# The edge loop's source one-hots: built by GpSimd instead of the vector engine

## The edit

POOL gets a walk of its own over the batch table (the `Place` registers) and makes `src_hot`: it copies the four source columns of the next visit into a buffer of the slot, then makes four one-hots with one tensor-scalar each, after the slot's `counts_full`. DVE keeps the one-hots of keys and places and no longer makes `src_hot`, which was one tensor-tensor of 128 x 500. PE waits for POOL's `src_ready` between the sums and the counts matmuls. POOL's scale and shift of the first norm moves into the rounds 1 to 10 of this walk, behind the source one-hots of slot 0.

```diff
--- before.py
+++ after.py
@@ -172,6 +172,7 @@
         sums = [slot_view(XR, 4480, 128, s) for s in range(SLOTS)]
         keys = [slot_view(XR, 4864, 8, s) for s in range(SLOTS)]
 
+        src_columns = [slot_view(XR, 4888, GROUP, s) for s in range(SLOTS)]
         NT = TABLE * GROUP
         idx = W[:, 6144:6144 + 2 * NT].bitcast(I32)
         quot = view(W, 6848, P, NT)
@@ -351,6 +352,8 @@
         converted = {n: sem(f"converted_by_{n}") for n in ("act", "dve", "pool")}
         var_ready, inv_std_ready = sem("var_ready"), sem("inv_std_ready")
         bmB_ready = sem("bmB_ready")
+        sources_ready, src_ready = sem("sources_ready"), [sem(f"source_hots{s}") for s in range(SLOTS)]
+        columns_ready = [sem(f"source_columns{s}") for s in range(SLOTS)]
         gelu_done, beta_added = sem("gelu_done"), sem("beta_added")
         degrees_known, bias_parts, own_ready = sem("degrees_known"), sem("bias_parts"), sem("own_ready")
         side_full, side_copied = sem("side_full"), sem("side_copied")
@@ -649,8 +652,38 @@
                 pl.wait_ge(inv_std_ready, norm_number[name, t] + 1)
                 pl.tensor_scalar(ln_nb[:, t:t + 1], ln_mv[:, t, 0:1], ln_rs[:, t:t + 1], -1.0, ALU.mult, ALU.mult).then_inc(shift_ready, 1)
 
-            for t in range(TILES):
-                scale_and_shift("h0", t)
+            n_rounds = rounds(pl)
+            pl.wait_ge(sources_ready, 1)
+            place = Place(pl)
+
+            def source_columns(s, i):
+
+                if not (isinstance(i, int) and i == 0):
+                    pl.wait_ge(src_ready[s], i)
+                    pl.sem_inc(passed, 1)
+                pl.tensor_copy(src_columns[s], src_rem[:, bass.ds(place.at() * GROUP, GROUP)]).then_inc(columns_ready[s], 1)
+                place.advance()
+
+            def source_hots(s, i):
+
+                pl.wait_ge(counts_full[s], i + 1)
+                pl.wait_ge(columns_ready[s], i + 1)
+                pl.sem_inc(passed, 1)
+                for j in range(GROUP):
+                    hot = pl.tensor_scalar(src_hot[s][:, j, :], iota_src, src_columns[s][:, j:j + 1], None, ALU.is_equal)
+                hot.then_inc(src_ready[s], 1)
+
+            source_columns(0, 0)
+            for i in range(SIDE):
+                for s in range(SLOTS):
+                    source_columns((s + 1) % SLOTS, i + (s + 1) // SLOTS)
+                    source_hots(s, i)
+                    if s == 0 and 1 <= i <= TILES:
+                        scale_and_shift("h0", i - 1)
+            with pl.Fori(SIDE, n_rounds) as i:
+                for s in range(SLOTS):
+                    source_columns((s + 1) % SLOTS, i + (s + 1) // SLOTS)
+                    source_hots(s, i)
 
             pl.wait_ge(counts_safe, 1)
             for s in range(TILES):
@@ -965,8 +998,8 @@
             nc.vector.tensor_reduce(b_max, by_batch(dst_f), AX, ALU.max).then_inc(tables, 1)
             chain(nc.vector.tensor_scalar(quot, src_f, 1.0 / TP, 0.5 / TP - 0.5, ALU.mult, ALU.add))
             chain(nc.vector.tensor_scalar(quot, quot, TO_INT, TO_INT, ALU.add, ALU.subtract))
-            did(nc.vector.scalar_tensor_tensor(out=src_rem, in0=quot, scalar=-float(TP), in1=src_f,
-                                               op0=ALU.mult, op1=ALU.add))
+            nc.vector.scalar_tensor_tensor(out=src_rem, in0=quot, scalar=-float(TP), in1=src_f,
+                                               op0=ALU.mult, op1=ALU.add).then_inc(sources_ready, 1)
             did(nc.vector.tensor_scalar(key_all[:, :, 0:GROUP], by_batch(quot), float(QSTEP), None, ALU.mult))
             low, high, span = stat[:, 1:2], small[0:TABLE, 73:74], small[0:TABLE, 14:15]
             ve.wait_ge(table_T, 1)
@@ -1000,9 +1033,6 @@
                 ve.wait_ge(counts_full[s], i + 1)
                 nc.vector.tensor_scalar(keys[s], key_all[:, bass.ds(b, 1), :].rearrange("p b j -> p (b j)"),
                                         step_base[:, bass.ds(step, 1)], None, ALU.subtract).then_inc(keys_ready[s], 1)
-                nc.vector.tensor_tensor(src_hot[s], iota_src.unsqueeze(1).broadcast_to([P, GROUP, TP]),
-                                        src_rem[:, bass.ds(b * GROUP, GROUP)].unsqueeze(2).broadcast_to([P, GROUP, TP]),
-                                        ALU.is_equal)
                 ve.wait_ge(keys_ready[s], i + 1)
                 for j in range(GROUP):
                     nc.vector.tensor_scalar(key_hot[s][:, j, :], iota_key, keys[s][:, j:j + 1], None, ALU.is_equal)
@@ -1433,6 +1463,7 @@
                                               edge_rows[s][:, j * D + f * P:j * D + (f + 1) * P], start=(j == 0),
                                               stop=(j == GROUP - 1), tile_position=(0, HOT * f))
                 mm.then_inc(sums_full[s], 1)
+                pe.wait_ge(src_ready[s], i + 1)
                 for j in range(GROUP):
                     mm = nc.tensor.matmul(psum[SLOTS + s][0:TP, 0:TILES * WIN], src_hot[s][:, j, :], key_hot[s][:, j, :],
                                           start=(j == 0), stop=(j == GROUP - 1))
```

## What the kernel has to compute

```python
# first graph layer: both terms of agg are sums over the edges of a node
msg = node_tokens[head] + relation_tokens          # relation_tokens: (41250, 512)
msg = msg @ Wm.T + bm
agg = segment_sum(msg, tail, num_segments=1250)
agg = agg / maximum(deg, 1.0)[:, None]
# second graph layer, the same edges
agg = segment_sum(x[src], dst, num_segments=1250)
```

## The kernel as it stood

| | before |
|---|---|
| median of 3 runs | 878.88 us (875.17 to 883.96) |
| the profiled execution, its own time | 871.05 us |
| span of its profile | 869.3 us |
| PE busy in the span | 720.7 us (83%) |
| DVE busy | 494.1 us (57%) |
| POOL busy | 234.9 us (27%) |
| HBM read | 131.05 MB |
| `src_hot` on DVE (L1003) | 82 times, 55.6 us, 678 ns each |
| `key_hot` on DVE (L1008) | 328 times, 83.5 us, 317 ns each |
| attribute rows, issue to landing | 6.3 and 6.5 us median |

### One profiled run, no edit

The page is one execution under the profiler, slowest core; times in us unless marked ns, Lnnn a source line. Parts: engine busy times, 40 slices in busy tenths (PEclk is TensorE's granted clock), DMA queues, the critical chain, the costliest instruction groups (busy, mean ns, idle before and its releaser), DMA issues.

```text
span 869.3 us, 14794 instructions
## 1 busy us (share of the span) xinstructions
PE 720.7 (83%) x5068; PEld 453.8 (52%) x5068; DVE 494.1 (57%) x1433; ACT 190.1 (22%) x355; POOL 234.9 (27%) x275
## 2 busy tenths in 40 slices
PE   2288999999978996886399992899999999698864
PEld 1155555555546783455355551788555555454421
DVE  6198997999889214986433334960232021611978
ACT  6012322111112100322011100431243121442103
POOL 3010010000004667421245532360000000210897
PEclk9599999999999999896599997899999999899788
DMA  8899998999997000324347765440600000400003
GB/s 216 292 347 373 370 363 324 381 391 408 363 350 196 10 1 1 95 71 132 125 147 240 245 212 151 122 195 30 262 0 1 0 1 0 197 1 1 0 1 118
DMA packets 31136, 146.29 MB, mean 168 GB/s; under 512 B 4130, under 2 KB 4380, under 8 KB 19795
## 3 DMA queue, kind: packets, MB, share of 16 engines
q1 hardware_dynamic: 27219, 132.71, 43.3%
q0 software_dynamic: 3840, 12.59, 3.8%
HBM read 131.05 MB, written 14.23 MB: 167 GB/s over the span
## 4 chain that ended last, share of the span: by engine, by line
PE 58%; DVE 15%; DMA 13%; POOL 6%; issue 4%; ACT 2%; POOLq 1%; SPq 0%; DVEq 0%; ACTq 0%
PE psum L1381 16%; PE psum L1432 7%; DMA X<-in_edge_attr 7%; PE psum L1515 6%; DMA spare<-in_edge_attr 5%; PE psum L1643 5%; PE psum L1654 4%; DVE late L1329 4%; PE psum L1421 4%; PE psum L1704 4%; PE psum L1437 2%; DVE ln_st L941 2%; POOL W L672 2%; DVE X L1273 1%; PE psum L1595 1%
## 5 line engine op out<-in xcount | busy, mean ns | idle before, releaser
L644 POOL TENSOR_TENSOR ln_rs<-ln_ve,small 125x1 f32<-125x1 f32 x60 | 45.0, 749 | 186.4 <-DVE ln_ve L943 184.6
L1432 PE MATMUL psum<-X 128*32 128x128 f32 x1728 | 61.8, 286 | 35.8 <-DMA X<-in_edge_attr 23.7
L1008 DVE TENSOR_SCALAR spare<-U,X 128x200 bf16<-128x200 f32 x328 | 83.5, 317 | 0.0
L1432 PEld LDWEIGHTS psum<-X 128*32 128x32 f32 x1728 | 46.9, 114 | 56.4 <-DMA X<-in_edge_attr 34.4
L1515 PE MATMUL psum<-AT,hi 125*128 125x500 f32 (+1 forms) x240 | 56.1, 369 | 21.3 <-ACT hi L784 17.8
L1381 PE MATMUL psum<-HT,W 128*128 128x417 f32 (+1 forms) x192 | 67.3, 512 | 0.0
L776 ACT ACTIVATE X<-psum 128x128 f32<-128x128 f32 x81 | 22.4, 277 | 193.2 <-PE psum L1432 193.2
L1381 PE MATMUL psum<-HT,late 128*128 128x417 f32 (+1 forms) x144 | 57.4, 555 | 3.2 <-DVE late L1329 2.2
L1515 PEld LDWEIGHTS psum<-AT,hi 125*128 125x128 f32 x240 | 41.4, 198 | 30.3 <-ACT hi L784 20.3
L1003 DVE TENSOR_TENSOR spare<-U 128x500 bf16<-128x500 f32 x82 | 55.6, 678 | 0.9 <-issue 0.9
L1515 PE MATMUL psum<-AT,lo 125*128 125x500 f32 (+1 forms) x240 | 54.6, 364 | 0.2 <-DVE lo L1066 0.2
(11 more groups left out here) (256 smaller groups left out, 1307.8 us busy)
## 6 DMA issues: line engine op xcount, KB each, us to landing
X<-in_edge_attr SPq DMA_DIRECT2D x54, 1024.0 KB, 6.3
spare<-in_edge_attr SPq DMA_DIRECT2D x27, 1024.0 KB, 6.5
picked_rows<-H SPq DMA_DIRECT2D x10, 448.0 KB
W<-in_moe_w SPq DMA_DIRECT2D x8, 512.0 KB, 7.3
W<-in_w SPq DMA_DIRECT2D x2, 2048.0 KB, 10.6
late<-in_tv_w SPq DMA_DIRECT2D x1, 4096.0 KB, 14.8
W<-in_tv_w SPq DMA_DIRECT2D x1, 4096.0 KB, 12.8
U<-expert_rows SPq DMA_DIRECT2D x9, 448.0 KB
```

The source lines that it names most:

```text
L644: pl.tensor_tensor(o, v, minus_half[0:v.shape[0], :], ALU.pow).then_inc(inv_std_ready, 1)
L1008: nc.vector.tensor_scalar(key_hot[s][:, j, :], iota_key, keys[s][:, j:j + 1], None, ALU.is_equal)
L1432: mm = nc.tensor.matmul(psum[s][HOT * f:HOT * (f + 1), 0:P], dst_hot[s][:, j, :], edge_rows[s][:, j * D + f * P:j * D + (f + 1) * P], star ...
```

## Expected

The prediction took DMA and DVE as almost equally full, with the DMA limiting any gain once DVE was relieved. About +6 us later visits, +15 us early rounds, less 3 us DVE waits gave about +18 us: 896 us, range 862 to 935.

## On the chip

Change in run time: +1.1%.

The changed kernel takes 888.02 us (median of 14 runs, 885.76 to 895.19); the kernel before took 879.83 us in the same comparison (14 runs, 874.67 to 883.96). The ratio formed by the comparison is 1.0114, 95% interval 1.0091 to 1.0138: slower by about 1%, 8 us by the medians and 10 us by the ratio. (The ratio is formed from the runs of one comparison and is not the quotient of the medians, which is 1.0093 here.)

What follows compares the result with a forecast made beforehand.

Steps and rivals of the forecast that it cites:

- slower by over 1%: Whole kernel: outcome given chance 0.55, against 0.25 for faster and 0.20 for within 1%.
- +15 us for the early rounds: Rounds 1 to 10: POOL's in-order wait for norm statistics and the work on them add about 15 us.
- +6 us for the later visits: Edge loop's later visits: POOL's column copy and four one-hots per visit add about 6 us.
- -3 us of DVE waits: Edge loop: with the source one-hots off DVE, some 3 us of DVE waits go away.
- I allow 1.5 us per round there: Rounds 1 to 10: allowance for POOL's statistics wait and about 1 us of work before the next slot's one-hots.
- I put a visit at 2.9 us of POOL: Edge loop: four one-hots and column copy, 2.4 to 2.8 us, put at 2.9 because POOL slows when others work.
- some 15 us: Edge loop: most that could be saved, 81 visits at about 2.62 us instead of 2.87, limited by the DMA.

## Afterwards

### Why the prediction was right, and which of its terms were not

The forecast was slower, 896 us within 862 to 935, with slower by over 1% as the likeliest case. Measured were 888.02 us and a ratio of 1.0114 (1.0091 to 1.0138): 8 to 10 us more, where about 18 had been forecast, and an interval that lies on both sides of 1%. Direction and range (73 us wide) held, and the direction not by luck: the largest term of the sum names the wait that the runs single out. Of the three terms (+15 us for the early rounds, +6 us for the later visits, -3 us of DVE waits), the first was too large, the second was not there, and the third is borne out, though weakly.

**The main cause is GpSimd's in-order wait for the norm statistics in rounds 1 to 10.** POOL waits, between the one-hots of slot 0 and those of slot 1, for statistics that DVE finishes only after PE has ended the round before. It thus cannot start slot 1's one-hots early, and PE stands at the counts matmuls: 10.0 us in the profile from 60 to 150 us, 8 times. In one round DVE's own one-hots for slot 1, which come behind the same statistics, were done 1.7 us after them, and POOL's 4.15 us. PE has little room to make up for the wait: before the change it was busy 46.53 of 50 us there and waited 0.6 us for the transfers in 90. The prediction weighed the DMA and DVE alone as the limits. The change as a whole took 1.0114 of the time before. With the scale and shift put behind slot 2 instead, and nothing else changed, the kernel took 877.77 us, 1.0009 of the kernel before (0.9977 to 1.0042). With the same work left behind slot 0 but on statistics a round old, it took 0.9989 (0.9970 to 1.0008). With the wait kept and the work behind it left out, the kernel still took 1.0067 (1.0033 to 1.0102), against 0.9990 with both left out.

**"I allow 1.5 us per round there", +15 us: the right place, too large.** One round of the trace shows PE waiting 1.29 us, and between the changed kernel and the one with the shift behind slot 2 lie 1.05% in ratio, some 9 us, or 0.9 us per round. The prediction counted the wait and the work behind it as one price. The runs part them: the work without the wait shows no cost (0.9989), and the wait without the work costs 0.7% (1.0067), the larger part by the middle of the intervals.

**"I put a visit at 2.9 us of POOL", +6 us in the later visits: this step failed.** The prediction reckoned 2.4 to 2.8 us for four one-hots and the column copy, and took 2.9 us because POOL slows when others work. That slowing did not show: a POOL one-hot took 628 to 639 ns in all six kernels that have POOL's walk, against the 622 ns read from the page before. In a row they overlap a little: four take 2.41 us in the round shown, and with the column copy a visit comes to about 2.7 us of POOL's time (173.1 and 16.6 us for some 71 visits). The loop gives it 2.8 to 3.0 us. From 150 to 270 us of the changed kernel PE waited for no one-hot of POOL. Without any scale and shift on POOL the kernel took 0.9990 of the time before (0.9963 to 1.0017), so the later visits and DVE's saving together, +3 us in the sum, came to -0.9 us (-3.2 to +1.5). The two other kernels that keep the scale and shift without the wait gave -1.0 us (-2.6 to +0.7) with statistics a round old and +0.8 us (-2.0 to +3.7) behind slot 2. POOL was busy 47.22 of 50 us from 100 to 150 us with the scale and shift behind slot 2, and PE's weight loads waited for it 0.6 us in 90.

**"Less some 3 us of DVE waits": borne out by the ratio.** With the source one-hots made by neither engine the kernel took 0.9959 (0.9923 to 0.9995), 3.6 us less by the ratio and 1 us by the medians. The loop moves 1 MB per visit, and in the later visits the loads fill the transfers: with DVE at 34.90 of 50 us instead of 44.78, that run moved 358 GB/s from 200 to 250 us, not more than the 378 before, and PE's matmuls waited 15.3 us for the transfers from 150 to 270 us and for no other engine. The prediction's "some 15 us" that could be won at most was too large as well. Its own figures, 81 visits at 2.62 us instead of 2.87, make 20 us; and the 378 GB/s of the best stretch in its rows give 2.77 us for 1.05 MB, so that by this rate some 8 us were left to win.

**What the two traces alone would have told wrongly.** They lie 17.2 us apart in span where the timed runs are 8 to 10 us apart. The start-to-start times of ACT's copies of the sums, one per visit, show where. The first of the 81 copies, at 17.5 to 17.9 us, lies far ahead of the others and is left out; the first column goes from the second copy to the 32nd, the other from there to the last, 49 visits.

| | first 30 of these visits, us | the rest of the loop, us |
|---|---|---|
| before | 89.7 | 138.5 |
| changed kernel | 102.0 | 142.2 |
| shift behind slot 2 | 87.6 | 145.5 |
| no scale and shift on POOL | 89.3 | 145.2 |
| one-hots made, not waited for | 89.4 | 145.8 |
| no source one-hots | 88.8 | 144.2 |
| work without the wait | 87.9 | 138.8 |
| wait without the work | 93.1 | 143.3 |

The first 30 visits sort the kernels by the wait: 102.0 and 93.1 us with it, 87.6 to 89.7 without. (The 93.1 us come from the quickest execution of that kernel, 878.77 us where the median is 884.45.) The rest of the loop ranges over 7 us in an order that follows neither POOL nor DVE: 138.5 us in the kernel before, 144.2 with no source one-hots on any engine, and 138.8 to 145.8 in the kernels where POOL makes them. The two traces near 138.5 us are of executions that were themselves quick for their kernels, 871.05 and 870.78 us. So the 3.7 us that the changed kernel seems to lose there against the trace before are not shown to be an effect of the change.

**What stays open.** How much the work adds behind the wait (1.0114 against 1.0067, intervals that overlap), and whether POOL's slowing of DVE costs anything: with POOL writing its one-hots and PE not waiting for them the kernel took 0.9995 (0.9960 to 1.0030), with the source one-hots left out on both engines 0.9959 (0.9923 to 0.9995). For the same reason it is open whether POOL's one-hots cost nothing in themselves or just what DVE saves.

### What to carry to other kernels

An engine that takes on work for a pipeline should not, in the same line, wait for something that the pipeline has only just produced: put the wait where its input is already old (here two slots later is worth 1%), or give the consumer another round. A nearly full helper engine is not by itself a bottleneck (POOL was busy 94% here without loss); look at what it waits for, and at whether it can work ahead. And before moving work off a busy engine, ask what the stretch costs with that work left out altogether: here 0.4%, because in the later visits the transfers were just as full.

### What the runs showed of the hardware

When POOL writes its one-hots, DVE's key one-hots (tensor-scalar, 128x200) take 357 ns instead of 320, though nobody reads what POOL writes; the place one-hots beside them (tensor-tensor of two inputs in memory, 128x128) do not grow, 278 against 285 ns. These are the runs in which POOL writes and PE does not wait, and in which no engine makes source one-hots. The Trainium skill's page GPSIMD Engine Reference, section Specifications, says that GpSimd shares its memory interfaces with VectorE and contends with DVE instructions in a 2-port mode or with two inputs in memory. The trace agrees that there is contention, but shows it on the form with a scalar per partition and not on the one with two inputs; for the latter the measurement decides. Whether the key one-hots ran in a 2-port mode no run shows.

Four POOL one-hots of 125 columns take 2.41 us and four DVE ones of 200 columns 1.03 us in the same round of the changed kernel. That is 4.8 against 1.3 ns per column. The Trainium skill's page GPSIMD Engine Reference, section Engine selection, calls GpSimd about 2 times slower for two-input elementwise work and roughly at line rate for one input; this form, a tensor with a scalar per partition, was 3.7 times slower per column here, start-up included.

The trace shows POOL standing in line: its one-hots for slot 1, whose inputs were there, did not start while the scale and shift ahead of them waited 0.29 us for DVE and then ran. The Trainium skill's page Perfetto Trace Analysis, section Tensor Engine Instruction (MATMUL, LD_WEIGHTS), says in passing that GpSimd is strictly first in, first out; the trace agrees.
